# SyncE loads one field's rows of every fourth tile by register; ScalarE copies them into place

## The diff under test

For tiles 5, 9 and 13 the rows of the last gathered field (field 21) are no longer gathered by POOL. In the four tiles before each of them SP takes 32 row numbers per tile, reads each from `findex` into a register, and issues a load of that single row of 33 numbers (132 bytes) into a new buffer, `sp_rows`. The loads of a tile stand behind the `reload_q` of the same turn of SP's sequence. When all 128 have landed, ACT copies them into `rows[1]` at the end of its tile 4, 8 or 12, behind `title_groups`; DVE waits for this copy before `fields` of tile 5, 9 or 13. The loops of POOL, DVE and ACT now turn three times over four tiles, SP's loop is unrolled, and PE's loop is as it was. To make room, `wneg` shares the buffer of `wrest[1]`.

```diff
--- before.py
+++ after.py
@@ -60,6 +60,10 @@
 FROM = [1, 1, 2, 2]
 LAST_G = F - 1
 
+SP_FIELD = G - 1
+SP_TILES = range(5, TILES - 2, 4)
+PER_TILE = P // 4
+
 CAND = BANK // EA - 1
 JS = -(-V // (CAND * P))
 QS = JS * P
@@ -98,6 +102,11 @@
 def gathered_of(t):
 
     return [f for f in range(F) if f < G or f - G not in own_of(t)]
+
+
+def pooled_of(t):
+
+    return [f for f in range(G) if not (t in SP_TILES and f == SP_FIELD)]
 
 
 def build(nc, table, own_table, own_index, title_table, field_index, field_value, title_index, title_value, video_t, video_wt,
@@ -138,13 +147,15 @@
 
         wconst = sb("wconst", [Q, PARTS - 1])
         count16 = sb("count16", [Q, P], i16)
-        wneg = sb("wneg", [Q, WORDS])
         wsum = sb("wsum", [Q, WORDS])
         wrow = sb("wrow", [Q, WORDS], i32)
         whi = sb("whi", [Q, WORDS], i32)
         wlo = sb("wlo", [Q, WORDS], i32)
         wpart = [sb(f"wpart{k}", [Q, WORDS], bf16) for k in range(PARTS - 1)]
         wrest = [sb(f"wrest{k}", [Q, WORDS]) for k in range(PARTS - 1)]
+
+        wneg = wrest[PARTS - 2]
+        sp_rows = sb("sp_rows", [P, EA])
 
         counting = sb("counting", [Q, P], bf16)
         part2 = sb("part2", [Q, WORDS, 2], bf16)
@@ -276,6 +287,8 @@
         picked_ready = sem("picked_ready")
         looked_up = sem("looked_up")
         gathers_begun = sem("gathers_begun")
+        sp_loaded = sem("sp_loaded")
+        rows_taken = sem("rows_taken")
         gathered = [sem(f"gathered{s}") for s in range(2)]
         scaled_ready = sem("scaled_ready")
         sums_ready = sem("sums_ready")
@@ -368,16 +381,27 @@
             reload_words(1)
             for n in range(EARLY, len(PIECES)):
                 load_piece(n)
-            for t in range(2):
-                reload_q(t + 3, 1 - t)
-            reload_words(2)
-            with sp.Fori(1, PAIRS - 2) as u:
-                for s in range(2):
-
-                    sp.sem_inc(loads_begun, 1)
-                    reload_q(2 * u + s + 3, 1 - s)
-                reload_words(u + 2)
-            reload_q(TILES - 1, 1)
+
+            def load_rows(t, first):
+
+
+                if first == 0 and t > SP_TILES[0]:
+                    sp.wait_ge(scaled_ready, t - 4 + 1)
+                sp.wait_ge(slots_ready, 2)
+                for p in range(first, first + PER_TILE):
+                    row = nc.values_load(findex[p:p + 1, t, SP_FIELD:SP_FIELD + 1], engines=[mybir.EngineType.SP],
+                                         min_val=0, max_val=F * V - 1,
+                                         skip_runtime_bounds_check_because="the row's number is clamped when it is made")
+                    sp.dma_start(sp_rows[p:p + 1, :], table[bass.ds(row, 1), :]).then_inc(sp_loaded, 16)
+
+            for t in range(TILES - 3):
+                reload_q(t + 3, 1 - t % 2)
+                if t % 2 == 0 and t // 2 + 2 < PAIRS:
+                    reload_words(t // 2 + 2)
+                if t > 0:
+                    n = (t - 1) // 4
+                    if n < len(SP_TILES):
+                        load_rows(SP_TILES[n], (t - 1) % 4 * PER_TILE)
             sp.wait_ge(total_step, 6)
             sp.dma_start(out, total[:]).then_inc(out_written, 16)
             sp.wait_ge(out_written, 16)
@@ -396,14 +420,14 @@
                 pool.wait_ge(index_ready, t + 1)
                 for f in gathered_of(t):
                     gather(t, f, gathered[t])
-            with pool.Fori(1, PAIRS - 1) as u:
-                for s in range(2):
-
-                    pool.wait_ge(index_ready, 2 * u + s + 1)
+            with pool.Fori(0, len(SP_TILES)) as v:
+                for n in range(4):
+
+                    pool.wait_ge(index_ready, 4 * v + n + 3)
 
                     pool.sem_inc(gathers_begun, 1)
-                    for f in range(G):
-                        gather(s, f, gathered[s])
+                    for f in pooled_of(n + 2):
+                        gather(n % 2, f, gathered[n % 2])
             pool.wait_ge(index_ready, TILES - 1)
             for f in range(G):
                 gather(0, f, gathered[0])
@@ -571,12 +595,14 @@
                 dve.wait_ge(deep_ready, t + 1)
                 nc.vector.tensor_tensor(h2[:], b2_sb[:], sums, ALU.add).then_inc(h2_biased, 1)
 
-            def fields(u, s, prepared):
+            def extra_of(s):
+                return sum(len(gathered_of(n)) - G for n in range(s, 2, 2))
+
+            def fields(u, s, prepared, arrived=None):
                 t = 2 * u + s
 
 
-                extra = sum(len(gathered_of(n)) - G for n in range(s, 2, 2))
-                dve.wait_ge(gathered[s], G * 16 * u + (G + extra) * 16)
+                dve.wait_ge(gathered[s], G * 16 * u + (G + extra_of(s)) * 16 if arrived is None else arrived)
 
                 if not isinstance(t, int) or t > 0:
                     dve.wait_ge(looked_up, looked_up_ahead(t + 1) + 1)
@@ -650,7 +676,7 @@
             dve.wait_ge(values_loaded, 16)
             nc.vector.tensor_copy(fvalue_p, fvalue[:, 0, :]).then_inc(value_moved, 1)
 
-            def tile(u, s):
+            def tile(u, s, arrived=None):
                 t = 2 * u + s
                 splitting = isinstance(t, int) and t == 0
 
@@ -659,7 +685,7 @@
                         for n in range(EARLY + a, EARLY + b):
                             subtract_high(n)
 
-                fields(u, s, prepared=True)
+                fields(u, s, prepared=True, arrived=arrived)
                 one_hots(u + s, 1 - s, [2])
                 look_up(t + 1, 1 - s, 0)
                 split(0, LATE_SLOTS)
@@ -688,9 +714,14 @@
             dve.wait_ge(weights_loaded, WEIGHTS)
             for s in range(2):
                 tile(0, s)
-            with dve.Fori(1, PAIRS - 1) as u:
-                for s in range(2):
-                    tile(u, s)
+            with dve.Fori(0, len(SP_TILES)) as v:
+                for n in range(4):
+                    if n == 3:
+                        dve.wait_ge(rows_taken, v + 1)
+
+                    fewer = {1: 0, 3: 1}.get(n)
+                    tile(2 * v + n // 2 + 1, n % 2,
+                         None if fewer is None else v * 16 * (2 * G - 1) + 16 * (G * (n // 2 + 2) + extra_of(1) - fewer))
             fields(PAIRS - 1, 0, prepared=False)
             one_hots(PAIRS - 1, 1, [2])
             look_up(TILES - 1, 1, 0)
@@ -925,6 +956,13 @@
                 nc.scalar.activation(q_hot[1][:], q_hot[1][:], ACT.Relu, bias=1.0,
                                      scale=-1.0).then_inc(q_hot_ready[1], 1)
 
+            def take_rows(t, rounds):
+
+
+                act.wait_ge(sp_loaded, P * 16 * rounds)
+                act.wait_ge(scaled_ready, t - 1)
+                nc.scalar.activation(rows[1][:, SP_FIELD, :], sp_rows[:], ACT.Copy).then_inc(rows_taken, 1)
+
             def copy_share(n):
 
                 act.wait_ge(share_transposed, n + 1)
@@ -1035,9 +1073,11 @@
             act.wait_ge(weights_loaded, WEIGHTS)
             tile(0, 0)
             tile(0, 1)
-            with act.Fori(1, PAIRS - 1) as u:
-                for s in range(2):
-                    tile(u, s)
+            with act.Fori(0, len(SP_TILES)) as v:
+                for n in range(4):
+                    tile(2 * v + n // 2 + 1, n % 2)
+                    if n == 2:
+                        take_rows(4 * v + SP_TILES[0], v + 1)
             tile(PAIRS - 1, 0)
             last_tile()
```

## What the kernel has to compute

```python
fm_first_order = first_tables[f_idx, idx] * Xv
emb = second_tables[f_idx, idx] * Xv[:, :, None]
sum_emb = jnp.sum(emb, axis=1)
fm_second_order = 0.5 * (sum_emb * sum_emb - jnp.sum(emb * emb, axis=1))
title_emb = jnp.sum(title_table[title_feature] * title_value[:, :, None], axis=1)
video_emb = video_feature @ video_W.T + video_b
deep_emb = jnp.concatenate([emb.reshape(B, F * E), title_emb, video_emb], axis=1)
x = jax.nn.relu(deep_emb @ W1 + b1)
x = jax.nn.relu(x @ W2 + b2)
total = fm_first_order.sum(1) + fm_second_order.sum(1) + x.sum(1) + bias[0]
```

## Where the time went without the edit

| what | us |
|---|---|
| median of 3 runs | 468.59 (468.57 to 470.23) |
| the profiled execution | 468.1 |
| its span in the trace | 466.3 |
| PE busy | 425.6 (91%) |
| DVE busy | 374.7 (80%) |
| POOL busy | 344.7 (74%), 363 instructions |
| ACT busy | 243.4 (52%) |

### One profiled run, no edit

How to read it: one execution, slowest core, us unless ns; L and a number is a source line. 1 busy time by engine, 2 the same in 40 slices (tenths; PEclk the granted TensorE clock), 3 DMA queues, 4 the chain that set the end, 5 groups by cost and what they waited for, 6 DMA issues and landing times.

```text
span 466.3 us, 13850 instructions
## 1 busy us (share of the span) xinstructions
PE 425.6 (91%) x5590; PEld 367.6 (79%) x5590; DVE 374.7 (80%) x636; ACT 243.4 (52%) x541; POOL 344.7 (74%) x363
## 2 busy tenths in 40 slices
PE   1456959999999999999999999999999999999996
PEld 0155848889898888988888798988979888897975
DVE  6939798689888798789977799877987979777733
ACT  1853966447272743717365372736627184562823
POOL 5787777777777777777777777777777777777771
PEclk9757997999999999999999999999999999999999
DMA  6984441211111111011111111121010211011110
GB/s 203 366 224 113 111 113 15 37 18 15 26 16 39 14 24 14 13 37 13 24 14 21 29 14 25 13 37 13 13 26 13 36 14 25 13 14 13 14 17 5
DMA packets 24344, 21.04 MB, mean 45 GB/s; under 512 B 8785, under 2 KB 23169, under 8 KB 24193
## 3 DMA queue, kind: packets, MB, share of 16 engines
q1 hardware_dynamic: 12608, 14.60, 10.4%
q0 software_dynamic: 11488, 6.09, 9.9%
q10 hardware_dynamic: 224, 0.03, 0.0%
HBM read 20.67 MB, written 0.02 MB: 44 GB/s over the span
## 4 chain that ended last, share of the span: by engine, by line
POOL 68%; issue 23%; PE 6%; DMA 1%; DVE 1%; ACT 1%; POOLq 0%; ACTq 0%
POOL rows L390 68%; PE pt L815 1%; PE pw L786 1%; PE pf L766 1%; PE pf L767 1%; PE pt L744 1%; DMA rows<-in_table,fslot 1%; PE pt L823 0%; DMA fbase<-in_field_base 0%; ACT h L996 0%; ACT xt L933 0%; PE pw L732 0%; DVE scaled L586 0%; PE pt L806 0%; PE pf L779 0%
## 5 line engine op out<-in xcount | busy, mean ns | idle before, releaser
L390 POOL DMA_INDIRECT rows<-in_table,fslot x359 | 344.5, 960 | 112.5 <-issue 109.2
L766 PE MATMUL pf<-own_high,q_hot 128*128 128x462 f32 x399 | 159.6, 400 | 0.7 <-DVE q_hot L550 0.7
L767 PE MATMUL pf<-own_rest,q_hot 128*128 128x462 f32 x399 | 150.5, 377 | 0.0
L888 ACT ACTIVATE weight<-pw 128x784 f32<-128x784 f32 x128 | 106.1, 863 | 39.6 <-PE pw L732 38.5
L815 PEld LDWEIGHTS pt<-xt,w_sb 128*128 128x128 f32 x840 | 97.3, 192 | 1.1
L815 PE MATMUL pt<-xt,w_sb 128*128 128x128 f32 x840 | 97.7, 277 | 0.0
L766 PEld LDWEIGHTS pf<-own_high,q_hot 128*128 128x128 f32 x399 | 76.5, 192 | 15.2 <-issue 5.5
L767 PEld LDWEIGHTS pf<-own_rest,q_hot 128*128 128x128 f32 x399 | 76.8, 193 | 7.8
L511 DVE TENSOR_TENSOR lo_hot<-lo,beside 128x2048 bf16<-128x2048 bf16 x64 | 77.6, 1212 | 0.0
L560 DVE SCALAR_TENSOR_TENSOR picked<-cand_of,ocand,pf 128x462 f32<-128x462 f32 x57 | 39.4, 691 | 30.8 <-PE pf L767 30.6
L896 ACT ACTIVATE title_sums<-pt 128x128 f32<-128x128 f32 x16 | 4.4, 276 | 105.8 <-PE pt L744 105.8
(11 more groups left out here) (111 smaller groups left out, 301.3 us busy)
## 6 DMA issues: line engine op xcount, KB each, us to landing
rows<-in_table,fslot POOLq DMA_INDIRECT x359, 2.3
piece<-in_own_table SPq DMA_DIRECT2D x10, 231.0 KB, 2.7
q_row<-q_rows SPq DMA_DIRECT2D x15, 128.0 KB
xt<-in_own_table SPq DMA_DIRECT2D x7, 231.0 KB
w_sb<-in_w SPq DMA_DIRECT2D x1, 1536.0 KB
h<-in_own_table SPq DMA_DIRECT2D x6, 231.0 KB, 4.7
weight<-in_video_t SPq DMA_DIRECT2D x1, 1024.0 KB, 5.0
scaled<-in_own_table SPq DMA_DIRECT2D x4, 231.0 KB
```

The source lines that it names most:

```text
L390: pool.indirect_dma_start(out=rows[s][:, f, :], out_offset=None, in_=table, in_offset=bass.IndirectOffsetOnAxis(ap=fslot[s][:, f:f + 1], a ...
L766: nc.tensor.matmul(pcand, hot[:, j, :], own_high[k][:, j, :], start=(j == 0), stop=False)
L767: last = nc.tensor.matmul(pcand, hot[:, j, :], own_rest[k][:, j, :], start=False, stop=(j == JS - 1))
L888: nc.scalar.activation(weight[:, :, first_item:first_item + n * GI].rearrange("p h (n i) -> p i h n", i=GI), pw[:, 2 * half:2 * half + 2, ...
```

## Timing with the edit

Slower: a run takes 25.2% more time than it did.

With the change the kernel takes 588.34 us (584.68 to 589.42) against 468.58 us for the kernel before. The ratio is 1.252 (95% interval 1.249 to 1.256): 119.8 us slower. That lies outside the 480 to 580 us of the prediction.

A forecast was written before the change was run, and what follows sets the result against it. It took POOL's gathers to set the pace, PE close behind, and SP's late row loads to stall ACT, DVE and PE: 468.6 us plus 48 for three stalls, less 4 for POOL's shorter work, gives 512 us, range 480 to 580.

The forecast's parts named there:

- the forecast of 512 us: Whole kernel: about 16 us standstill before tiles 5, 9 and 13, 48 us less 4, on 468.6 us.
- a guess of 0.7 us: SP's row loads: register read and issue together at 0.7 us a row, so last rows land at 361.9 us.
- this course: SP from 0.86 us a row: 32 rows exceed a tile's 27.5 us, so it falls behind over all four tiles.
- the other one: SP at 0.7 us a row: only the last 32 rows late, about 16 us stall before tiles 5, 9 and 13.
- the prediction's own sum: Last rows' landing on SP: 337.5 + 32 x 0.7 + 2 = 361.9 us, against ACT reaching the copy at 345.88.
- The landing: End of SP's last row load in a tile: about 2 us until the data has landed.
- The credit for the gathers: Three gathers off POOL, 3 x 1.25 = 3.75 us; PE could take up about 4 us from tile 5 on.
- The recorded sum for 1.0 us a row: SP falling behind over four tiles: stalls grow to some 37 us each, kernel near 575 us.

## Review

### Why the prediction was wrong

**The direction and the place held.** The prediction said that SyncE's last 32 rows would land behind the place where ScalarE copies them, and that all engines would stand still in front of tiles 5, 9 and 13. That is what the trace shows: ScalarE waited 117.0 us in three pieces for the last single-row load, VectorE 118.7 us for ScalarE's copy, TensorE 120.1 us for ScalarE to empty its PSUM banks. What did not hold is the course of the delay: the forecast of 512 us had SyncE keep up and be late by one quarter only, and in fact it fell further behind with every quarter.

**The main cause of the 119.8 us.** SyncE needs 0.96 us for a row: 0.50 for reading its number into a register, 0.26 for issuing the load, the rest register operations and gaps. Thirty-two rows take 30.6 us, and a tile lasts 27.5. So SyncE falls behind over the four tiles, and its last quarter (the last 32 of 128 rows), which is issued late in the tile even when SyncE is on time, lands 39 us after ScalarE is ready for it. Two changes that leave all the work in place show both halves. With the 32 reads put in front of the 32 loads the kernel took 519.1 us; with every quarter moved one tile earlier as well it took 465.8 us, less than the 468.7 of the kernel before beside it. With three gathers dropped and nothing loaded in their place it took 465.3 us.

**The step that failed: the cost of a row.** The sum put in a guess of 0.7 us for a register read and an issue together, with no row of the profile for the read; measured were 0.96. The error counts more than in proportion. At 0.7 us SyncE keeps up with the tiles, and a stall has the length of one late quarter, 16 us. Above some 0.81 us (27.5 us less 1.6 us a tile for SyncE's other loads and the gaps, over 32) the lateness adds up over four quarters. The prediction named this course, with 0.86 us as its edge, but gave its point to the other one.

**The terms that carried the time out of the range.** The guess alone does not explain the miss of the range. With the measured 30.7 us a quarter in the prediction's own sum, the last row lands at 337.5 + 4 x 30.7 - 3 x 27.5 + 2 = 379.8, a stall is 379.8 - 345.9 = 33.9 us, and the total is 468.6 + 3 x 33.9 - 4 = 566 us, inside the 480 to 580. Three things make up the 22 us from there to 588:

- The stalls were 39.0 us each, not 33.9, which is 15 us. SyncE's other loads and the gaps around them were put at nothing between the quarters, and take 5.3 us before the last one (128.1 us from the start of the first quarter for tile 5 to the end of the last, of which 122.8 in the four quarters). The landing, put at 2 us, took 1.0 and gives a part back.
- Some 6 us lie behind the stalls, 2 for each.
- The credit for the gathers was 3.0 us, not 4.

The recorded sum for 1.0 us a row is short as well: in its own terms a stall comes to 337.5 + 4 x 32 - 3 x 27.5 + 2 - 345.9 = 39 us and the total to 582 us, not 37 and 575. The upper bound of 580 us thus lay below one of the prediction's own cases.

**Why 0.7 looked right.** The guess itself came from no row, but it fits reads and issues that stand among their own kind. With one register read per 32 loads, the loads stood 0.32 us apart (481.9 us for the kernel); with 32 reads and a single load, the reads stood 0.30 us apart (481.1 us). Where they alternate, the read grows from 0.27 to 0.50 us. With the reads in front a row cost 0.72 us, the stalls were 16.4 us each, and the kernel's 519.1 us is close to the 512 that the sum gave for 0.7. The Trainium skill, "Runtime: NRT & Kernel Launch", section Instruction fetch mechanics, gives some 200 ns per register for a TENSOR_LOAD that fills registers from HBM. The numbers here lie in SBUF, and the runs have 271 ns for reads in a row and 499 ns for reads between loads. An estimate with the page's 0.2 us for the read, and the 0.44 us from load to load in the kernel before, would have been 0.64 us a row; against the measured 0.96 it misses the longer read and what alternation costs.

**The credit for POOL.** The prediction took 4 us off for the three gathers. Dropping them alone gave 3.0 us. The trace of that kernel has TensorE busy for all of the 270 us between 150 and 420, where it was idle for 3.6 us before, and 82% of its chain that ended last is TensorE's; so TensorE sets the pace there, and not all of the 3.75 us could come through. From 465.3 us the account of the changed kernel is 465.3 + 117.0 = 582.3, and 6 us more are lost, 2 for each stall.

**A term that was missing: TensorE's restart.** After a stall TensorE's granted clock is 0.50 for some 7 us, where it is 1.00 in the same part of a tile of the kernel before. The time beyond the wait itself, against the 465.3 us without stalls, was 1.2 us per stall of 4.0 us (32 reads and one load), 1.0 per 4.5 (one read per 32 loads), 1.8 per 8.8 (16 rows a tile), 1.6 per 16.4 (the reads in front) and 2.0 per 39 (the change); what part of that is the clock and what the refilling of the buffers wasn't separated. The Trainium skill, "TensorE: Matmul & The Clock Gate", section What's actually happening, says that an idle TensorE falls back to 1.2 GHz and that work releases it again. The granted clock here agrees: 0.50 behind the standstill, then 1.00.

**What is not shown** is why a read behind an issue takes 0.23 us longer (0.50 against 0.27). It is a property of the order, since the same instructions in another order don't have it; whether the read waits for something that the issue left going can't be told from these traces.

### What to carry to other kernels

When work is moved to an idle sequencer, first divide the time of a tile by the items that it must handle there: read, register operations, issue and gaps count for each, and if the cost comes near the quotient, a small error in the cost turns one late item into a growing delay. Then look at the last item, not at the sum: it must land before its consumer even if the sequencer is on time, so prefetch it a whole tile ahead. And read the numbers in a batch before issuing the loads; here that alone took the kernel from 588.3 to 519.1 us.

### What the runs showed of the hardware that was not expected

- A register read from SBUF on SyncE takes 0.27 us among reads and 0.50 us between DMA issues (and 0.45 us where a single one stands between other loads and a row of 32 loads); the issue takes 0.23 us among issues and 0.26 us between reads.
- A single-row load of 132 bytes costs SyncE 0.23 to 0.26 us to issue, against 0.33 to 0.37 for the broadcast load of the indices over 128 partitions. The 384 of them added 768 packets to the queue, two for each, and POOL's cadence of 1.25 us stayed untouched where SyncE's rows came in time.
- With the loops turned over four tiles instead of two, and three gathers fewer, no cost of the longer loop bodies appeared: the kernel with the gathers dropped was 3.0 us faster than the one before.
